# A sweep's products that contract 24 rows instead of 40, beside score products of 60 rows

**Profile.** The page is one execution under the profiler, slowest core; times in us unless marked ns, Lnnn a source line. Parts: engine busy times, 40 slices in busy tenths (PEclk is TensorE's granted clock), DMA queues, the critical chain, the costliest instruction groups (busy, mean ns, idle before and its releaser), DMA issues. The chain is left out here.

```text
span 1950.7 us, 49683 instructions; the slowest of 8 cores (1925.1 to 1950.7 us)
## 1 busy us (share of the span) xinstructions
PE 1782.1 (91%) x19589; PEld 709.1 (36%) x19589; DVE 1756.9 (90%) x2887; ACT 1647.4 (84%) x3180; POOL 1233.7 (63%) x1859
## 2 busy tenths in 40 slices
PE   3347599999999999999999999999999999999997
PEld 3113123333333333333433333333333333334334
DVE  5777899999999999999999989999999999999913
ACT  3013019999999999999999979999999999999995
POOL 6224667767766777767776667666667777677700
PEclk9558558999999999999999989888999999999999
DMA  9994885444344433444465874333344444443231
GB/s 288 325 337 127 182 137 130 125 122 120 96 134 123 121 111 114 132 116 121 122 141 134 122 161 119 112 106 100 119 130 109 122 115 130 116 117 117 83 98 27
DMA packets 248153, 261.49 MB, mean 134 GB/s; under 512 B 96878, under 2 KB 220391, under 8 KB 244335
## 3 DMA queue, kind: packets, MB, share of 16 engines
q1 hardware_dynamic: 220501, 249.12, 46.6%
q10 hardware_dynamic: 27418, 9.20, 2.6%
HBM read 249.92 MB, written 8.33 MB: 132 GB/s over the span
## 5 line engine op out<-in xcount | busy, mean ns | idle before, releaser
L635 DVE CUSTOM_DVE_ANT_0 swept<-X,adj_row 128x1024 f16<-128x1024 f32 x1248 | 1467.3, 1221 | 47.6 <-PE X L663 36.0
L1066 ACT ACTIVATE prob<-S 128x512 f32<-128x512 f32 x2704 | 1404.9, 594 | 38.4 <-PE S L1147 27.9
L1167 PE MATMUL O<-prob,v_pad 128*32 128x256 f32 x10816 | 878.2, 397 | 18.6 <-ACT o_sb L1098 18.6
L1147 PE MATMUL S<-q_blk,k_res 60*128 60x256 f16 x5408 | 873.4, 277 | 11.1 <-ACT S L1089 5.4
L663 PE MATMUL X<-mk,mq 40*128 40x512 f16 x2496 | 779.1, 400 | 19.2 <-DVE m_part L635 15.7
L594 POOL TENSOR_TENSOR sums<-sums 128x512 f32<-128x512 f32 (+4 forms) x520 | 315.7, 607 | 367.1 <-DVE sums L632 332.6
L663 PEld LDWEIGHTS X<-mk,mq 40*128 40x128 f16 x2496 | 230.2, 95 | 563.2 <-DVE m_part L635 332.5
L596 POOL TENSOR_SCALAR sums<-sums 128x512 f32<-128x512 f32 (+4 forms) x520 | 364.2, 700 | 45.5
L1147 PEld LDWEIGHTS S<-q_blk,k_res 60*128 60x128 f16 x5408 | 310.3, 95 | 128.4 <-ACT prob L1066 90.6
L1167 PEld LDWEIGHTS O<-prob,v_pad 128*32 128x32 f32 x10816 | 214.4, 108 | 315.2 <-issue 288.5
L599 POOL TENSOR_TENSOR sums<-sums 128x512 f32<-128x512 f32 (+3 forms) x416 | 288.9, 695 | 34.8
(11 more groups left out here) (107 smaller groups left out, 465.4 us busy)
## 6 DMA issues: line engine op xcount, KB each, us to landing
adj_key<-in_adj_keys SPq DMA_DIRECT2D x338, 256.0 KB, 4.0
adj_row<-in_adj SPq DMA_DIRECT2D x156, 512.0 KB, 4.0
row<-in_adj_own SPq DMA_DIRECT2D x26, 1664.0 KB, 11.8
adj_end<-in_adj SPq DMA_DIRECT2D x52, 128.0 KB, 2.2
mq<-q_planes SPq DMA_DIRECT2D x50, 64.0 KB
out_planes<-o_sb SPq DMA_DIRECT2D x192, 9.0 KB
q_blk<-q_planes SPq DMA_DIRECT2D x78, 32.0 KB
k_res<-k_planes SPq DMA_DIRECT2D x15, 128.0 KB
```

The costliest lines, as they stand in the source:

```text
L635: nc.vector.tensor_tensor_reduce(out=swept[u % 2][:], in0=X[u % 2][:], in1=adj_row[gi % 3][:].rearrange("p (a b) -> p a b", a=2), scale=1. ...
L1066: nc.scalar.activation(prob[born(j, d // 4) % QR][:, d % 4, :], S[b][:], ACT.Exp, scale=2.0).then_inc(s_e[b], 1)
L1147: done = nc.tensor.matmul(S[b][:, t * QB:(t + 1) * QB], k_res[base:base + KR, d // 2, (2 * s + t) * P:(2 * s + t + 1) * P], q_blk[n % 2][b ...
L1167: done = nc.tensor.matmul(O[32 * d:32 * d + 32, 0:QB], v_pad[:, 2 * s + t, 4 * q + d, :], prob[born(j, q) % QR][:, d, t * QB:(t + 1) * QB] ...
```

**Starting point.**

- time before, median of 2 runs: 1936.24 us (1935.4 to 1937.08)
- span of the profiled execution, slowest core: 1950.7 us (cores 1925.1 to 1950.7)
- busy share PE, DVE, ACT, POOL: 91%, 90%, 84%, 63%
- products of the sweep (X), of 512 and 256 columns: 2496 at 400 ns, 416 at 282 ns
- products of the scores (S): 5408 at 277 ns
- products of the values (O): 10816 at 397 ns
- VectorE's pass over X: 1248 at 1221 ns
- ScalarE's exponential: 2704 at 594 ns
- mean granted TensorE clock, cores 0 and 5: 0.941, 0.927

**Computes.**

```python
q = (x @ Wq.T).reshape(d, n, h)      # d = 128, n = 3327, h = 8
k = (x @ Wk.T).reshape(d, n, h)
v = (x @ Wv.T).reshape(d, n, h)
a = jnp.einsum('dnh,dmh->dnm', q, k) * d ** (-0.5)
a = a + adj + adj
a = jax.nn.softmax(a, axis=2)        # over m, the keys
out = jnp.einsum('dnm,dmh->dnh', a, v).reshape(n, h * d)
return out @ Wo.T
```

**Patch.** The constant that says how many rows the sweep's products contract goes from 40 to 24. It is used only in the two `matmul` calls of `maximum`. The sixteen rows that are no longer read hold zeros.

```diff
-    KR, XR = 60, 40
+    KR, XR = 60, 24
```

**Outcome.** Slower: a run takes 128.3% more time than it did.

The kernel after takes 4431.43 us (4430.8 to 4432.07, 2 runs) against 1936.24 us: 2.283 times as long, 95% interval 2.2729 to 2.2931. The profiled execution's slowest core has a span of 4429.0 us, and all eight lie between 4423.9 and 4429.0 us.

A forecast was written before the change was run, and what follows sets the result against it. TensorE, ScalarE and VectorE were taken to bound the middle of the kernel. 284 us before, 4,083 of sweep steps less 13, about 115 of tail and 25 of end made some 4,480 us; predicted 4,460 us, range 2,720 to 4,580.

The forecast's parts named there:

- Unlike heights wait: Main phase: sweep and score products of unlike height wait for each other, giving four stretches in line per step.
- The clock stays at half: While the sweep lasts: fewer rows work at once, so TensorE stays at 1.2 GHz and a step takes 3.17 us.
- the full-clock case: Main phase if the clock rises: a step of 1.85 us against 1.18, 860 us more, about 2,790 us in all.
- 284 us before: Time ahead of the main phase, put at 284 us.
- 4,083 for 1,288 steps of 3.17: Main phase steps that carry the sweep, at 1.2 GHz: 1.01 us for value products plus 4 x 0.54 us each.
- less 13: Main phase: 13 us taken off for twelve steps without value products.
- 115 for the tail: The tail's steps, now without a sweep: about 115 us.
- 25 for the end: The end of the kernel, after the tail's steps: 25 us.

**Why the prediction was right, and where its sum was off.**

**The cause.** The kernel after takes 4431.4 us because two things are lost together. First, a product that contracts at most 32 rows does not overlap one that contracts 60. The sweep's and the scores' products, which had started at the same moment on different halves of the array, now stand in line, four stretches a step where there were two. Second, with that the clock never leaves 1.2 GHz while the sweep lasts: granted 0.50, with TensorE busy 4,000 of 4,000 us. With the sweep's products at 33 rows, nine of them zeros, the kernel takes 1937.1 us; at 32 rows, 4431.6 us. The columns, the bytes and the number of products are the same in both.

**Unlike heights wait: right, and shown.** The prediction read it from one place in the kernel before, where a 24-row product and a 40-row one on other rows started 0.54 us apart at half clock. After the change that same 24-row product starts together with the sweep's, now as short as itself, and the sweep's and the scores' are 0.53 to 0.54 us apart. Putting like products side by side (values, sweep, sweep, score, score), with 24 rows kept, brought the kernel to 2067.9 us. So it is the change between heights that costs, and not the 24 rows by themselves. The Trainium skill, in "TensorEngine Tiling (Array Packing)", "Key Properties", says: "Changing tiling mode (not just tile) drains the TensorE", and "Tiling Modes" lists row tiles of 32, 64 and 128. The traces agree: the border lies between 32 and 33 rows, and 128 against 60 rows waits as well.

**The clock stays at half: right, and more than the overlap.** The prediction took it from a stretch of the kernel before that was busy without a gap and still at 0.50. With the scores cut to 32 rows (which leaves out a part of the scores and gives other numbers), sweep and scores are alike and overlap as before; the mean clock still was 0.517 of full and the kernel took 2964.9 us. With sweep and scores at all 128 rows, where nothing overlaps, it was 0.97 and 2374.6 us. So overlap by itself neither brought the full clock nor was needed for it. What goes with the clock in these runs is how many rows work at a time, as the prediction had it: with 24 rows kept and like products put together, two products of a kind work at once again, and the clock rose. No run changed this alone; that the other numbers in the kernel with scores of 32 rows have no part in its clock is not shown. The kernel after lost its clock through the lost overlap, then, and not through the 24 rows alone. One thing the prediction did not have is that the level depends on what ran earlier. With sweep products of 128 rows the clock had risen by 244 us, ahead of the main phase, on all cores; with 24 rows every core came to the main phase at 0.50. The Trainium skill says in "TensorE: Matmul & The Clock Gate", "Part 1: The HAM clock gate", that "the default state is throttled, and activity releases the throttle", and describes the gate as set by how busy the engine has been. Read as the busy time of the profile's rows, that doesn't hold here: TensorE was busy 4,000 of 4,000 us at 0.50.

**The two shares.** With the sweep's products at 128 rows beside scores of 60, six cores ran at a mean clock of 0.954 to 0.961 and took 2781 to 2793 us, and two at half clock took 4441 and 4443 us, from one program with the four stretches in line on all of them. A step was 1.86 us on one kind and 3.17 us on the other. So the lost overlap costs about 850 us when the clock is full (2,786 less 1,936), and the clock about 1,650 us more. The prediction had 2,790 us for the full-clock case. That a 24-row sweep could run at full clock in this order was not seen in any run; the 850 us is taken from the tall one, whose stretches are as long. The 850 us hold two things themselves. With sweep and scores both at 128 rows, nothing overlaps but heights are alike, and a step is 1.54 us; with unlike heights it is 1.86 us, as starts are 0.32 us apart instead of 0.21 to 0.23. That puts some 435 us down to the lost overlap and some 415 us to the changes of height. The shares also depend on the order in which they are taken. With the overlap kept and the clock low (scores of 32 rows) the kernel took 2964.9 us, so the clock comes to 1,029 us and the rest, lost at half clock, to some 1,467 us.

**The sum: off by 65 us, in two terms.** The terms given (284 us before, 4,083 for 1,288 steps of 3.17, less 13, 115 for the tail, 25 for the end) add up to 4,494 us; the text rounded that down to 4,480 and then forecast 4,460. No term stands behind these 34 us, and that they brought the forecast nearer to the outcome was luck. The profiled core took 4,429. A step is 3.15 us, not 3.17, which makes 26 us. The other 39 us are the tail, the term that was most off: with the end it was put at 140 us and took 101 us (4327.75 to 4429.0). The prediction does not say for which clock its 115 us stand; the some 70 steps would take 109 us at the 1.55 us that they had at half clock. But with the sweep over, the clock rose in the fourth of them, and a step then took about 1.09 us, as the timeline of core 0 shows:

```profile
4330.85 1.08 PE L1167 MATMUL O<-prob,v_pad 128*32 128x256 f32 x8
...
4333.69 0.64 PE L1167 MATMUL O<-prob,v_pad 128*32 128x256 f32 x8
```

**The range was wider than the outcome needed** because the clock was left open between two levels, some 1,700 us apart in time. The runs showed the clock to be a near thing in kernels close to this one: with like products together it rose where half clock had been held likelier, and with a sweep of 128 rows it came out both ways.

**What to carry to other kernels.**

Before you trim the rows that a product contracts, look at which products it overlaps in the timeline: zeros that keep it in its neighbours' class cost nothing (33 and 40 rows beside 60 here). At half clock the step grew from 1.98 to 3.15 us without them; at full clock, with unlike heights of 128 and 60 rows, it was 1.86 us against 1.11. Where a short product is wanted all the same, put products of like height next to each other (2067.9 us here). Read the granted clock beside the rows that work at a time, and not beside the busy share alone. Here a change that left fewer of them at work kept the engine at 1.2 GHz for 4,000 busy microseconds, and the longer time hid two causes that had to be priced apart.

**What was not expected of the hardware.**

One program gave two clocks. With the sweep at 128 rows and the scores at 60, all cores ran the same order of products, and six stayed at or near full clock (at 0.81 for a stretch on some) through the main phase while cores 3 and 6 stayed at half. The parting lies at the start of the main phase. Windows of core 0 and then of core 3:

```profile
284.00:288.00 4.00, 3.52 (x17) 1.23 (x17) 4.00 (x9) 2.17 (x4) 0.00 (x0) 1.00 0.87 156
```

```profile
270.00:280.00 10.00, 9.09 (x37) 2.46 (x38) 9.30 (x18) 1.57 (x4) 7.81 (x10) 0.81 0.41 70
280.00:284.00 4.00, 3.39 (x11) 0.73 (x10) 3.52 (x6) 1.56 (x4) 1.71 (x6) 0.64 0.66 78
284.00:288.00 4.00, 4.00 (x14) 1.03 (x12) 2.96 (x5) 1.70 (x4) 0.00 (x0) 0.50 0.97 176
```

Core 3 came to the main phase at 0.81, fell to half near 283 us, where TensorE still had short waits between products, and did not come back in 4,000 us of busy work; core 0 ran the same products at 1.00 and kept it. The same work thus held a full clock on some cores and did not raise a half one on others. Core 6 also came at 0.81 and fell. Why these two fell, and cores 2 and 7, which came at 0.81 as well, did not and later rose to 1.00, is open.

The kernel with 24 rows and like products together is the other side of this: it raised the clock from 0.50 on every core, but after four to fourteen steps with values (ten on core 1, at 317 us), where the kernel before had needed two to four (three on core 5, at 304 us).
